# Shifted input transfers, reordered input splitting, and a K projection without the class tokens of images 8 to 15, in a one-block vision transformer on one core

**Profiler page.** One profiled execution on the slowest core, in us unless ns is written; L12 is line 12 of the kernel. 1 busy time (PEld: TensorE's weight loads), 2 busy tenths in 40 slices (PEclk: granted clock), 3 DMA queues, 4 the chain that ended last, 5 costly groups with the idle time before them and its releaser, 6 DMA issues.

```text
span 117.3 us, 4230 instructions
## 1 busy us (share of the span) xinstructions
PE 113.3 (97%) x1735; PEld 105.9 (90%) x1735; DVE 84.7 (72%) x219; ACT 66.3 (57%) x147; POOL 63.5 (54%) x92
## 2 busy tenths in 40 slices
PE   6999999999999999999999999999999999999991
PEld 6989998779878999999999999999999999999990
DVE  0849879659969757879797979787967889134282
ACT  4538844877236545767676766456230139976640
POOL 6100193799144465669876989937002146999000
PEclk9999999999999999999999999999999999999999
DMA  3999999997745530000000000000000000000014
GB/s 106 308 371 403 414 417 443 404 341 161 160 120 127 130 92 0 6 6 0 6 6 0 6 0 6 6 0 8 0 6 0 0 6 0 0 0 0 8 45 162
DMA packets 3947, 12.52 MB, mean 107 GB/s; under 512 B 914, under 2 KB 1545, under 8 KB 3416
## 3 DMA queue, kind: packets, MB, share of 16 engines
q1 hardware_dynamic: 3634, 11.70, 28.8%
q10 hardware_dynamic: 294, 0.55, 2.1%
HBM read 9.21 MB, written 0.61 MB: 84 GB/s over the span
## 4 chain that ended last, share of the span: by engine, by line
PE 87%; DMA 5%; DVE 3%; ACT 1%; SPq 1%; issue 0%; DVEq 0%
PE bank L1009 24%; PE bank L1085 12%; PE bank L913 12%; PE bank L1135 8%; PE bank L1150 8%; PE bank L1064 7%; PE bank L1047 5%; DMA xw_sb<-in_xw 5%; PE bank L1033 5%; PE bank L876 4%; DVE xw_lo L611 3%; PE bank L888 2%; ACT xw_hi L453 1%; DVE late L856 1%; SPq L260 1%; PE bank L956 1%
## 5 line engine op out<-in xcount | busy, mean ns | idle before, releaser
L1009 PE MATMUL bank<-xn_hi,wqk_hi 128*128 128x288 f32 (+1 forms) x64 | 20.5, 321 | 0.0
L321 POOL TENSOR_TENSOR rs<-ve,power 128x1 f32<-128x1 f32 (+1 forms) x10 | 6.0, 605 | 26.4 <-DVE ve L647 26.4
L1009 PE MATMUL bank<-xn_lo,wqk_hi 128*128 128x288 f32 (+1 forms) x64 | 19.1, 299 | 0.0
L1009 PE MATMUL bank<-xn_hi,wqk_lo 128*128 128x288 f32 (+1 forms) x64 | 19.0, 297 | 0.0
L367 POOL TENSOR_TENSOR probs<-probs,rinv 128x296 f32<-128x296 f32 x16 | 12.6, 790 | 7.3 <-DVE rinv L789 7.0
L362 POOL TENSOR_TENSOR SM<-SM,top 128x296 f32<-128x296 f32 x16 | 10.6, 683 | 5.4 <-DVE top L778 5.4
L1009 PEld LDWEIGHTS bank<-xn_hi,wqk_hi 128*128 128x128 f32 x64 | 12.0, 188 | 0.8 <-DVE xn_lo L685 0.2
L338 POOL TENSOR_TENSOR wqk_lo<-wqk_sb,wqk_hi 128x512 fp32r<-128x512 f32 x8 | 10.3, 1287 | 4.3 <-ACT wqk_hi L523 4.1
L504 ACT ACTIVATE z_hi<-bank,cols 128x296 fp32r<-128x296 f32 x16 | 7.2, 504 | 8.6 <-PE bank L1064 8.6
L1009 PEld LDWEIGHTS bank<-xn_lo,wqk_hi 128*128 128x128 f32 x64 | 12.0, 188 | 0.0
L1009 PEld LDWEIGHTS bank<-xn_hi,wqk_lo 128*128 128x128 f32 x64 | 12.0, 188 | 0.0
(11 more groups left out here) (94 smaller groups left out, 321.3 us busy)
## 6 DMA issues: line engine op xcount, KB each, us to landing
xw_sb<-in_xw SPq DMA_DIRECT2D x6, 424.0 KB, 6.1
w_sb<-in_w SPq DMA_DIRECT2D x2, 1024.0 KB, 12.1
wqk_sb<-in_wqk SPq DMA_DIRECT2D x1, 1536.0 KB, 16.4
Vc<-Vt SPq DMA_DIRECT2D x11, 128.0 KB
wv_sb<-in_wv SPq DMA_DIRECT2D x2, 512.0 KB, 8.2
wo_sb<-in_wo SPq DMA_DIRECT2D x1, 1024.0 KB, 20.0
wqk_sb<-in_wqk SPq DMA_DIRECT2D x1, 512.0 KB, 8.9
out<-late SPq DMA_DIRECT2D x4, 128.0 KB, 1.7
```

Of the source, the lines that this page charges most:

```text
L1009: last = mm(dst, a[:, w], src, start=(m == 0), stop=(m == len(terms) - 1))
```

**Old kernel.**

- time, median of 3 runs: 118.87 us (118.61 to 119.21)
- the profiled execution's own time: 119.06 us
- its span in the profile: 117.3 us
- PE busy: 113.3 us, 97% of the span, 1735 matmuls
- DVE busy: 84.7 us, 72%
- ACT busy: 66.3 us, 57%
- POOL (GpSimd) busy: 63.5 us, 54%
- granted TensorE clock: 0.999 of full speed
- 4.28 to 11.70 us: PE busy 7.18, DVE 5.46, ACT 4.84 of 7.42 us; DMA 355 GB/s
- 11.70 to 17.46 us: PE busy 5.73, DVE 4.62, ACT 3.59 of 5.76 us; DMA 412 GB/s
- 58.22 to 64.13 us, one pair of heads: PE busy 5.91, DVE 5.03, ACT 4.24, POOL 4.36 of 5.91 us

**Reference program.**

```python
patches = x -> (16, 36, 768)
proj = einsum('bnd,ed->bne', patches, W) + b
h = concatenate([cls, proj], axis=1) + pos_embed          # (16, 37, 256)
n = layernorm(h)
q, k, v = W_Q n + b_Q, W_K n + b_K, W_V n + b_V           # 16 heads of 64
s = q k^T / 8;  s[key > query] = -1e5                     # causal mask
h = h + W_O (softmax(s) v) + b_O
h = h + quantized(W2) relu(quantized(W1) layernorm(h) + b1) + b2
```

**Change tried.** The input tensor is laid out anew on the host, and its transfers are cut elsewhere: the first holds the weights of slice 0 and the first two tiles' tokens (512 columns), the next five take 848 columns each across the slices' borders (the rest of a slice, then the weights and the first two tiles of the next), and a seventh the last 336. The casts on ACT, the subtractions on DVE and PE's order and waits follow these pieces. The building of `onehot` (two copies on DVE) moves from before the first piece to between the subtractions of slice 1, and the subtraction of the last 336 columns to behind the variance of tile 0. K of images 8 to 15 is projected from the 288 patch columns alone; the class-token column of each of these eight images is copied by DVE from image 0, and the scores of the second half wait for that copy too.

```diff
@@ -59,7 +59,10 @@
 
 FIRST = SEQ + 2
 
-PIECE = DIM + 128
+CUT = DIM + 256
+
+PARTS = [(0, CUT)] + [(k * (TOKENS + DIM) + CUT, (k + 1) * (TOKENS + DIM) + CUT) for k in range(KP - 1)] + [
+    ((KP - 1) * (TOKENS + DIM) + CUT, KP * (TOKENS + DIM))]
 
 EARLY = 4
 
@@ -120,7 +123,8 @@
             [("below_z", [128, BLOCKS * FF], F32), ("z_hi", [128, PAIRS * TOKENS], F32R),
              ("wo_hi", [128, PAIRS * DIM], F32R)],
             [("h_lo", [128, FT * TOKENS], F32R)])
-        xw_sb, xw_hi, xw_lo = (a[:, :].rearrange("p (k n) -> p k n", k=KP) for a in (xw_sb, xw_hi, xw_lo))
+        xw_in, xw_his, xw_los = xw_sb[:, :], xw_hi[:, :], xw_lo[:, :]
+        xw_hi, xw_lo = (a[:, :].rearrange("p (k n) -> p k n", k=KP) for a in (xw_hi, xw_lo))
         Vc = Vc[:, :].rearrange("p (b n) -> p b n", n=FF)
         Vt = Vt[:, :].rearrange("p (i n) -> p i n", n=FF)
         h_lo = h_lo[:, :].rearrange("p (f n) -> p f n", f=FT)
@@ -194,14 +198,15 @@
         D_BANK = [B[0], B[1], B[2], B[3], B[5]]
 
 
-        ld_xw = [sem(f"ld_xw{k}") for k in range(KP)]
+        ld_xw = [sem(f"ld_xw{n}") for n in range(len(PARTS))]
         ld_small, ld_cols, ld_rows = sem("ld_small"), sem("ld_cols"), sem("ld_rows")
         ld_wqk01 = sem("ld_wqk01")
         ld_wv = [sem("ld_wv0"), sem("ld_wv1")]
         ld_wqk, ld_wo, ld_w1, ld_w2 = (sem(f"ld_{n}") for n in ("wqk", "wo", "w1", "w2"))
         filled, rows_of_ready, onehot_ready = sem("filled"), sem("rows_of_ready"), sem("onehot_ready")
         consts_ready, mask_ready = sem("consts_ready"), sem("mask_ready")
-        ones_ready, zeros_ready, no_query = sem("ones_ready"), sem("zeros_ready"), sem("no_query")
+        ones_ready, zeros_ready, no_query, class_keys = (
+            sem(n) for n in ("ones_ready", "zeros_ready", "no_query", "class_keys"))
         xwh_done, xw_ready, weights0_done = sem("xwh_done"), sem("xw_ready"), sem("weights0_done")
         fh_done, first_ready = sem("fh_done"), sem("first_ready")
         woh_done, wo_ready = sem("woh_done"), sem("wo_ready")
@@ -256,8 +261,8 @@
 
         @block.sync
         def _(sp):
-            for k in range(KP):
-                sp.dma_start(xw_sb[:, k, :], xw[k]).then_inc(ld_xw[k], 16)
+            for n, (a, b) in enumerate(PARTS):
+                sp.dma_start(xw_in[:, a:b], xw[128 * a:128 * b].rearrange("(p c) -> p c", p=128)).then_inc(ld_xw[n], 16)
             sp.dma_start(first_sb[:, :], first_rows).then_inc(ld_small, 16)
             for k in range(KD):
                 sp.dma_start(wv_sb[:, k, :], wv[:, k, :]).then_inc(ld_wv[k], 16)
@@ -448,16 +453,15 @@
                 act.wait_ge(v_done, at + 1)
                 act.activation(Vt[0:n, i, half * 512:half * 512 + 512], V_BANK[at][0:n, :], ACT.Copy).then_inc(v_ready, 1)
 
-            def inputs_hi(k, a, b):
-                act.wait_ge(ld_xw[k], 16)
-                act.activation(xw_hi[:, k, a:b], xw_sb[:, k, a:b], ACT.Copy).then_inc(xwh_done, 1)
-
-            inputs_hi(0, DIM, PIECE)
-            inputs_hi(0, PIECE, XWC)
-            for k in range(1, KP - 1):
-                inputs_hi(k, 0, XWC)
-            inputs_hi(KP - 1, 0, PIECE)
-            inputs_hi(KP - 1, PIECE, XWC)
+            def inputs_hi(n, a, b):
+                act.wait_ge(ld_xw[n], 16)
+                act.activation(xw_his[:, a:b], xw_in[:, a:b], ACT.Copy).then_inc(xwh_done, 1)
+
+            inputs_hi(0, DIM, CUT)
+            inputs_hi(1, CUT, XWC)
+            inputs_hi(1, XWC, XWC + CUT)
+            for n in range(2, KP + 1):
+                inputs_hi(n, *PARTS[n])
             act.wait_ge(ld_small, 16)
             act.wait_ge(filled, 5)
             act.activation(first[0:FIRST, :], first_sb[:, :], ACT.Copy).then_inc(fh_done, 1)
@@ -600,32 +604,31 @@
         def _(dve):
             dve.memset(ones[:, :], 1.0).then_inc(ones_ready, 1)
 
+            def inputs_lo(his, a, b):
+                if his:
+                    dve.wait_ge(xwh_done, his)
+                dve.tensor_tensor(xw_los[:, a:b], xw_in[:, a:b], xw_his[:, a:b].bitcast(F32),
+                                  ALU.subtract).then_inc(xw_ready, 1)
+
+            dve.wait_ge(ld_xw[0], 16)
+            dve.tensor_copy(xw_his[:, 0:DIM], xw_in[:, 0:DIM]).then_inc(weights0_done, 1)
+            dve.wait_ge(weights0_done, 1)
+            inputs_lo(0, 0, DIM)
+            inputs_lo(1, DIM, CUT)
+            inputs_lo(2, CUT, XWC)
+            inputs_lo(3, XWC, XWC + CUT)
             dve.wait_ge(rows_of_ready, 4)
             for part in range(2):
                 dve.tensor_copy(onehot[64 * part:64 * part + 64, :].rearrange("p (m s) -> p m s", m=IMAGES),
                                 rows_of[:, :].unsqueeze(1).broadcast_to([64, IMAGES, SEQ])).then_inc(onehot_ready, 1)
 
-            def inputs_lo(k, his, a, b):
-                if his:
-                    dve.wait_ge(xwh_done, his)
-                dve.tensor_tensor(xw_lo[:, k, a:b], xw_sb[:, k, a:b], xw_hi[:, k, a:b].bitcast(F32),
-                                  ALU.subtract).then_inc(xw_ready, 1)
-
-            dve.wait_ge(ld_xw[0], 16)
-            dve.tensor_copy(xw_hi[:, 0, 0:DIM], xw_sb[:, 0, 0:DIM]).then_inc(weights0_done, 1)
-            dve.wait_ge(weights0_done, 1)
-            inputs_lo(0, 0, 0, DIM)
-            inputs_lo(0, 2, DIM, XWC)
-            for k in range(1, EARLY):
-                inputs_lo(k, k + 2, 0, DIM)
-                inputs_lo(k, k + 2, DIM, XWC)
-            for k in range(EARLY, KP - 1):
-                inputs_lo(k, k + 2, 0, XWC)
-            inputs_lo(KP - 1, KP + 1, 0, PIECE)
+            inputs_lo(4, XWC + CUT, 2 * XWC)
+            inputs_lo(4, 2 * XWC, 2 * XWC + CUT)
+            for n in range(3, KP):
+                inputs_lo(n + 2, *PARTS[n])
             dve.wait_ge(fh_done, 1)
             dve.tensor_tensor(first[64:64 + FIRST, :], first_sb[:, :], first[0:FIRST, :].bitcast(F32),
                               ALU.subtract).then_inc(first_ready, 1)
-            inputs_lo(KP - 1, KP + 2, PIECE, XWC)
 
             def values_weights_lo(half):
                 c = slice(half * 512, half * 512 + 512)
@@ -698,6 +701,7 @@
                                   apply_absolute_value=True).then_inc(abs_done, 1)
 
             together(variance0(0))
+            inputs_lo(KP + 2, *PARTS[KP])
             together(variance0(1), refine0(0))
             together(refine0(1))
             transposed_lo(0)
@@ -738,8 +742,15 @@
                 dve.wait_ge(proj_done, 4 * j + c + 3)
                 if j == 0 and c == 0:
                     dve.wait_ge(ld_cols, 16)
-                dve.tensor_scalar(KT[:, c * HALF:(c + 1) * HALF], J_BANK[c][:, 0:HALF],
-                                  cols_of(1, j), None, ALU.add).then_inc(k_ready, 1)
+                if c == 0:
+                    dve.tensor_scalar(KT[:, 0:HALF], J_BANK[0][:, 0:HALF], cols_of(1, j), None, ALU.add).then_inc(k_ready, 1)
+                else:
+                    dve.tensor_scalar(patches(KT[:, HALF:TOKENS]),
+                                      J_BANK[1][:, 0:BLOCKS * (SEQ - 1)].rearrange("p (m s) -> p m s", m=BLOCKS),
+                                      cols_of(1, j), None, ALU.add).then_inc(k_ready, 1)
+                    dve.wait_ge(k_ready, 2 * j + 1)
+                    dve.tensor_copy(KT[:, HALF:TOKENS].rearrange("p (m s) -> p m s", s=SEQ)[:, :, 0:1],
+                                    KT[:, 0:1].unsqueeze(1).broadcast_to([128, BLOCKS, 1])).then_inc(class_keys, 1)
 
             keys(0, 0)
             keys(0, 1)
@@ -920,34 +931,32 @@
             for _ in range(WARM):
                 mm(B[7][:, 0:128], ones[:, :], ones[:, :], start=True, stop=True)
             pe.wait_ge(weights0_done, 1)
-            pe.wait_ge(xwh_done, 1)
-            embed(0, 0, (0,))
-            pe.wait_ge(xwh_done, 2)
-            for i in range(1, NT):
-                embed(i, 0, (0,))
-            pe.wait_ge(xw_ready, 1)
-            for i in range(NT):
-                embed(i, 0, (1,))
-            pe.wait_ge(xw_ready, 2)
-            for i in range(NT):
-                embed(i, 0, (2,))
-            for k in range(1, EARLY):
-                tiles = range(NT if k < EARLY - 1 else LATE)
-                pe.wait_ge(xwh_done, k + 2)
+            for k in range(EARLY):
+                pe.wait_ge(xwh_done, k + 2 if k else 1)
+                for i in range(2):
+                    embed(i, k, (0,))
+                pe.wait_ge(xw_ready, (1, 4, 6, 7)[k])
+                for i in range(2):
+                    embed(i, k, (1,))
+                if k == 0:
+                    pe.wait_ge(xw_ready, 2)
+                for i in range(2):
+                    embed(i, k, (2,))
+                tiles = range(2, NT if k < EARLY - 1 else LATE)
+                pe.wait_ge(xwh_done, k + 3 if k else 2)
                 for i in tiles:
-                    embed(i, k, (0,))
-                pe.wait_ge(xw_ready, 2 * k + 1)
-                for i in tiles:
-                    embed(i, k, (1,))
```

(16 more changed lines are left out.)

**Effect.** The kernel now needs 0.72% more time.

The changed kernel took 119.91 us against 119.06 us of the kernel before (medians of 22 runs each): a ratio of 1.0072, with a 95% interval of 1.0054 to 1.0091. It is slower by about 0.85 us, where 118.4 us had been forecast. The ratio leaves out three executions of the changed kernel, of 120.88 to 121.55 us, that took over 1.5% longer than its shortest. The profiled execution took 119.36 us, the second shortest of the 22, with a span of 117.6 us at a granted clock of 1.000; against the profiled execution of the kernel before (119.06 us) it shows 0.3 us of the loss.

The account below looks back on a forecast made before the run. From the first values pass TensorE alone was taken to bound the kernel; before that, the third transfer, a cast and DVE's subtractions. 118.87 less 0.2 (K) and 0.25 (embedding) gave 118.4 us, range 117.8 to 119.0.

Parts of the forecast that it names:

- shorter K passes: K projection of images 8 to 15: 48 passes of 288 instead of 296 columns, about 4 ns less each, 0.2 us less.
- copies that cost nothing: Eight small class-token copies on DVE, beside the softmax sums, where DVE has 0.9 us idle in a pair of 5.9.
- an embedding that ends earlier: Embedding, before the first values pass: to end near 17.2 us instead of 17.46, 0.25 us less.
- TensorE was to resume near 8.1 us: Embedding, at the third piece: it ends 336 columns sooner, so TensorE resumes near 8.1 us instead of 8.51.
- the postponed subtraction: End of the embedding: DVE's last subtraction, moved later, holds tile 2 for some 0.2 us.
- a lead of 0.4 us: Embedding transfers: the third piece ends 336 columns sooner in the stream, 0.4 us at about 390 GB/s.
- The forecast's way to the other side: Embedding: third piece no sooner, nine leftover matmuls on top, DVE's later order stalls TensorE; about 119.5 us, slower chance 0.09.

**Why the prediction was wrong.**

The forecast was 118.4 us from 118.87, in two terms: 0.2 us less from shorter K passes with copies that cost nothing, and 0.25 us less from an embedding that ends earlier. The kernel came out slower by 0.72% (0.54 to 0.91), about 0.85 us. The base of the forecast was the median of three runs; over 22 runs the kernel before took 119.06 us, so 0.2 us of the distance is not the change's, and the 0.45 us forecast as gain stand against the 0.85 us of loss.

**The main cause is the copy of the class-token column.** The change copies the column of K for the class token of images 8 to 15 on DVE, eight elements per partition in each pair of heads, and the second half of the scores waits for it. With the change's whole K part alone in the kernel before (shorter passes and the copies) the loss was 0.59% (0.33 to 0.85), 119.83 against 119.22 us; with the embedding part alone (the new transfers, casts, subtractions and order, and no copy) 0.14% (-0.05 to 0.34). The two add up to 0.73%, against the 0.72% measured. With the copies alone, all passes as long as before, the kernel was 1.43% (1.13 to 1.72) slower, 120.86 against 119.03 us; as those copies also waited for the bias addition in front of them and so started 0.12 us later than the change's, this shows that the copies can cost so much, not what they cost in the change.

**The step that failed is that the copies fall beside the sums of the softmax, where DVE has 0.9 us idle in a pair of 5.9, and so should cost nothing.** Idle time of the pair as a whole was taken for slack at the place of the copy. Nearly all of DVE's idle time lies in one piece, before it gets K's first half from TensorE (0.81 us idle ahead of the bias addition at 62.28 us in the kernel before). Behind that point its instructions follow each other without a gap: bias, sums, reciprocal, bias, copy, sums, reciprocal; then GpSimd divides and TensorE transposes. In most pairs TensorE has six to twelve projection passes and the scores to run meanwhile. After pair 6 there is no projection left, only 0.7 us of scores, and the kernel before already waited there: its eight transposes took 1.04 us of the chain instead of 0.71. So every delay of that chain is paid. From the start of K's first bias to the end of GpSimd's last division, the kernel before needed 2.90 us (74.12 to 77.02) and the one with the embedding part alone 2.90 too; the changed one needed 3.30 (73.99 to 77.29), the K part alone 3.31, and three kernels whose column DVE read from PSUM instead 3.02 to 3.03.

**The copy was also not small.** No price had been put on it. It takes 0.16 to 0.17 us when no division of probabilities has begun on GpSimd, and 0.37 to 0.73 us when one is under way or starts with it: it then ends 0.02 to 0.04 us after GpSimd's instruction does. The same eight elements read from PSUM took 0.21 to 0.23 us in every pair, division or not. The Trainium skill says in "SBUF — State Buffer", section "Who interferes with whom", that of a VectorE instruction in a 2-port mode (a copy can run in one) and a GpSimd instruction the one issued first keeps the other out for the whole of its instruction. The trace agrees, with 0.50 us behind GpSimd's division and 0.17 us ahead of it, though no row shows in which mode the copy ran. When the copy and the division started together, as in pair 3 with the K part alone, the copy took 0.73 us, and the scores, whose second half waits for it, stretched from 0.85 to 1.15 us. There 0.04 us between DVE and GpSimd decide; in the profiled execution of the change the copy started that much ahead in pair 3 and took 0.17 us. That may be one reason why this execution (119.36 us) lost less than the median (119.91); no row of a longer execution of the changed kernel shows it.

How the pairs' stretch compares, from the end of the values of tile 4 to the first output pass, by the chains of waits:

| kernel | from, to (us) | length |
|---|---|---|
| before | 36.92, 77.67 | 40.75 |
| the change | 36.67, 77.94 | 41.27 |
| the K part alone | 37.09, 78.69 | 41.60 |
| the copy alone | 37.46, 79.61 | 42.15 |
| the K part, column from PSUM behind K's first bias | 36.69, 77.71 | 41.02 |
| the change, column from PSUM behind K's first bias | 37.30, 78.19 | 40.89 |
| the change, column from PSUM behind K's second bias | 37.85, 79.59 | 41.74 |
| the embedding part alone | 36.92, 77.68 | 40.76 |

How much of the loss is the waiting for GpSimd and how much the mere extra instruction is settled only in part. Read from PSUM, the column adds 0.12 us to the chain after pair 6 (3.02 against 2.90), read from SBUF 0.40, so at this place some 0.28 us is the waiting. By the times the K part went from a loss of 0.59% to one of 0.31% (0.13 to 0.49) with the column from PSUM; these intervals overlap, so the share of the whole loss stays open. The kernels that read PSUM also had a wait of their own: TensorE's next projection, which overwrites that bank, waited for the column. Once, ahead of the projection of pair 2, this cost 0.14 us where the column was read behind K's first bias, and TensorE idled 0.84 us where it was read behind the second; that last kernel took 120.82 us against 119.22. So the 0.31% holds more than the extra instruction alone.

**The shorter passes: right.** In the projection of K the change's passes started 0.132 us apart with 288 columns against 0.136 with 296, 0.2 us in 48 passes. The gain was there, and the copies cost several times as much.

**The embedding: the size was wrong.** TensorE was to resume near 8.1 us, when the third transfer had been cast, and to end the embedding 0.25 us earlier. That gain showed in no time: with the embedding part alone the kernel took 119.44 us against 119.22. In the profiled execution of the change TensorE had no wait near 8.1 us, the postponed subtraction held it for 0.18 us, as forecast, and the values passes began 0.12 us earlier than before; but from one execution to another this start scatters by over a microsecond: 17.20, 17.46, 17.85 and 17.98 us in four traces with the old order, 17.34, 17.48, 18.00 and 18.39 in four with the new one. One thing that scatters is when the pieces land: in three traces of the new order the third piece had been cast by 6.9 us and the fourth landed at 7.7 to 8.1 us, in the other the third landed only at 7.54. Another is how long TensorE runs at about half its pace at the start, until 5.0 to 6.6 us (below). The forecast took one landing time as fixed and built a lead of 0.4 us on it. Whether the new order loses a little on average (0.14%, -0.05 to 0.34) can't be said.

**The forecast's way to the other side was the wrong one.** It put a slower result (119.5 us) on late landings and late subtractions, not on the copy, and left a chance of 0.09 for a slower result; the range ended at 119.0.

**What to carry to other kernels.**

The idle time of an engine in a period is no slack for one more instruction; follow the chain from where that instruction would stand to the next engine that waits, and look for the round of the loop in which nothing covers it (here the last but one, where a wait of 0.3 us already stood). Here a small SBUF-to-SBUF copy on VectorE beside a GpSimd division cost what was left of GpSimd's instruction (up to 0.73 us), not its own 0.17 us; a source in PSUM avoided that (0.21 to 0.23 us), but the instruction still counted in a chain without gaps, and TensorE's next projection had to wait for it. Saving 4 ns in 48 matmuls did not pay for eight instructions in such a chain.

**What the runs showed of the hardware.**

Two things had not been expected. The eight-element copy took 0.16 to 0.73 us by what GpSimd was doing, as told above. And TensorE started the embedding at about half its pace: in the changed kernel the passes of 256 columns started 0.21 us apart from 4.48 to 6.39 us and 0.117 apart from then on. That fits the lower and the higher of its two clock levels, 1.2 and 2.4 GHz, but it is read from the pace alone: the granted clock of both stretches is recorded as 1.00. The weight loads change with it (timeline of the change, 128 and 80 columns):

```profile
5.98 0.33 PEld L887 LDWEIGHTS bank<-xw_lo,xw_hi 128*128 128x128 f32 x1
6.19 0.24 PEld L887 LDWEIGHTS bank<-xw_hi 128*80 128x80 f32 x1
6.40 0.15 PEld L887 LDWEIGHTS bank<-xw_lo,xw_hi 128*80 128x80 f32 x1
...
7.57 0.19 PEld L887 LDWEIGHTS bank<-xw_hi 128*128 128x128 f32 x1
```

The warm-up matmuls had run back to back from 1.1 us in both kernels. By the weight loads and starts, the quicker pace was reached at about 5.0, 5.2, 6.3 and 6.6 us in the four traces with the embedding of before, and at about 5.2, 5.7, 5.8 and 6.4 us in the four with the new one, so a late one is no effect of the new order. In the change's trace these slow passes lie on the chain, since TensorE runs from 4.47 us on without a wait.
